# Field-pair products with a learned kernel: half of each add of the two inner-dimension halves moves from GpSimd to an accumulating DMA

### What does this kernel compute?

```python
# r_x: (2048, 32, 64), L0_rec_kernel: (64, 496, 64), both float32
row, col = np.triu_indices(32, k=1)      # 496 pairs of fields
p = x[:, row]
q = x[:, col]
out = jnp.einsum('bni,oni,bno->bn', p, kernel, q)
```

### What was edited?

The two chunks `c` of the sum no longer take the same way. After the first two products of a quad half (`h = 0` and `h = 1` of `c = 0`), GpSimd issues a DMA that reads `prod` at `h = 1, c = 0` and accumulates it onto `h = 0, c = 0`, both in SBUF: 128 partitions of 1024 floats, 4 KB each. After the fourth product GpSimd adds the part `c = 1` itself, 1024 elements in each partition where it was 2048. The matmuls that sum the half wait for both. In the page and in the diff `a` is the index of the two rows of a chunk.

```diff
@@ -63,6 +63,10 @@
     return sum(JOBS[n][0] == "quad" for n, _ in HALVES[:m])
 
 
+def quads_in_buffer_before(m, p):
+    return sum(JOBS[HALVES[i][0]][0] == "quad" for i in range(p, m, PBUF))
+
+
 def x_slot(k):
     return k if k < XSLOTS else k - 2
 
@@ -116,6 +120,7 @@
         added = sem("added")
+        dma_added = [sem(f"products_{p}_added_by_dma") for p in range(PBUF)]
         half_summed = sem("half_summed")
@@ -219,10 +224,13 @@
             for m, (n, b) in enumerate(HALVES):
                 if JOBS[n][0] == "quad":
                     p = m % PBUF
+                    v = prod[:, p].rearrange("p h c a n -> p h c (a n)")
+
+                    pool.wait_ge(prod_ready, chunks_before(m) + 2)
+                    pool.dma_start(v[:, 0, 0], v[:, 1, 0], accum_op=ALU.add).then_inc(dma_added[p], 16)
 
                     pool.wait_ge(prod_ready, chunks_before(m) + 4)
-                    v = prod[:, p].rearrange("p h c a n -> p h (c a n)")
-                    nc.gpsimd.tensor_tensor(v[:, 0], v[:, 0], v[:, 1], ALU.add).then_inc(added, 1)
+                    nc.gpsimd.tensor_tensor(v[:, 0, 1], v[:, 0, 1], v[:, 1, 1], ALU.add).then_inc(added, 1)
@@ -274,6 +282,7 @@
                 if JOBS[n][0] == "quad":
 
+                    pe.wait_ge(dma_added[m % PBUF], 16 * quads_in_buffer_before(m, m % PBUF) + 16)
                     pe.wait_ge(added, quads_before(m) + 1)
                     ones = ones_quad
```

### What did one profiled run look like?

One profiled execution on the slowest core, in us unless ns is written; L12 is line 12 of the kernel. 1 busy time (PEld: TensorE's weight loads), 2 busy tenths in 40 slices (PEclk: granted clock), 3 DMA queues, 4 the chain that ended last, 5 costly groups with the idle time before them and its releaser, 6 DMA issues.

```text
span 615.8 us, 7393 instructions
## 1 busy us (share of the span) xinstructions
PE 592.3 (96%) x3136; PEld 194.7 (32%) x3136; DVE 573.9 (93%) x496; ACT 11.4 (2%) x18; POOL 510.2 (83%) x124
## 2 busy tenths in 40 slices
PE   3999999999999999999999999999999999999997
PEld 1323333333333333333323323332333323333331
DVE  3889999999999989999989989998989989898995
ACT  0000000000000000000000000000000000000000
POOL 0468999999999959999959959995959959595992
PEclk9899999999999999999999999999999999999999
DMA  8999310010500100023050003205004041040000
GB/s 292 406 407 405 129 34 12 15 35 7 169 19 11 37 15 30 10 71 113 10 159 29 31 15 84 95 15 166 14 31 153 27 127 57 22 133 18 1 17 18
DMA packets 22864, 52.90 MB, mean 86 GB/s; under 512 B 2224, under 2 KB 10928, under 8 KB 22832
## 3 DMA queue, kind: packets, MB, share of 16 engines
q1 hardware_dynamic: 20384, 47.98, 22.9%
q10 hardware_dynamic: 2448, 4.46, 1.9%
HBM read 47.97 MB, written 4.46 MB: 85 GB/s over the span
## 4 chain that ended last, share of the span: by engine, by line
DVE 81%; POOL 8%; PE 6%; issue 2%; DMA 1%; POOLq 1%; SPq 0%; ACT 0%; DVEq 0%
DVE prod L320 81%; POOL prod L225 8%; PE tps L236 4%; PE rps L283 3%; DMA xs<-x_t 1%; POOLq L94 1%; SPq L137 0%; SPq L133 0%; ACT sums L198 0%; DVEq L319 0%
## 5 line engine op out<-in xcount | busy, mean ns | idle before, releaser
L225 POOL TENSOR_TENSOR prod<-prod 128x2048 f32<-128x2048 f32 x112 | 509.2, 4546 | 92.9 <-DVE prod L320 84.5
L320 DVE TENSOR_TENSOR prod<-tps,mult 128x1024 f32<-128x1024 f32 x464 | 536.2, 1217 | 23.7 <-PE tps L236 20.3
L236 PE MATMUL tps<-xs,weights 64*128 64x512 f32 x1920 | 450.1, 607 | 9.7 <-DMA xs<-x_t 5.5
L236 PEld LDWEIGHTS tps<-xs,weights 64*128 64x128 f32 x1920 | 169.0, 187 | 291.2 <-issue 206.1
L283 PE MATMUL rps<-prod,ones_quad 128*32 128x512 f32 x896 | 119.3, 604 | 10.7 <-POOL prod L225 10.7
L320 DVE TENSOR_TENSOR prod<-tps,xs 128x1024 f32<-128x1024 f32 x32 | 37.8, 1220 | 13.9 <-DMA xs<-x_t 7.7
L283 PEld LDWEIGHTS rps<-prod,ones_quad 128*32 128x32 f32 x896 | 17.6, 107 | 96.7 <-issue 72.9
L283 PE MATMUL rps<-prod,ones_pair 128*32 128x512 f32 x192 | 25.2, 604 | 0.0
L198 ACT ACTIVATE sums<-rps 128x512 f32<-128x512 f32 x17 | 10.1, 597 | 601.2 <-PE rps L283 601.2
L244 PE MATMUL tps<-xs,weights 64*64 64x512 f32 x128 | 15.6, 602 | 0.0
L283 PEld LDWEIGHTS rps<-prod,ones_pair 128*32 128x32 f32 x192 | 3.9, 108 | 18.0 <-DVE prod L320 14.4
## 6 DMA issues: line engine op xcount, KB each, us to landing
mult<-x_multipliers SPq DMA_DIRECT2D x22, 1024.0 KB, 9.1
xs<-x_t SPq DMA_DIRECT2D x32, 512.0 KB, 14.5
weights<-w_t SPq DMA_DIRECT2D x56, 128.0 KB, 2.1
sums_t<-sums ACTq DMA_DIRECT2D x17, 256.0 KB, 2.0
weights<-w_t SPq DMA_DIRECT2D x12, 64.0 KB, 1.7
```

Source lines behind the costliest of these rows:

```text
L225: nc.gpsimd.tensor_tensor(v[:, 0], v[:, 0], v[:, 1], ALU.add).then_inc(added, 1)
L236: last = nc.tensor.matmul(tps[:, buf, row, :], weights[E * row:E * row + E, slot, 128 * h:128 * h + 128], x_part(row, k, b, c), start=True ...
L320: nc.vector.tensor_tensor(prod[:, m % PBUF, h, c], tps[:, i % TBUF], multiplier(job, h, b, c), ALU.mult).then_inc(prod_ready, 1)
```

### How long did it take before?

| | before |
|---|---|
| median of 3 runs | 619.26 us (617.68 to 619.65) |
| profiled execution, its own time | 617.74 us |
| profiled execution, span | 615.8 us |
| granted TensorE clock, mean | 0.997 |
| PE busy | 592.3 us (96%) |
| DVE busy | 573.9 us (93%) |
| POOL busy | 510.2 us (83%) |
| ACT busy | 11.4 us (2%) |

### Did it help?

New time over old: 1.0416, so slower.

| | before | changed |
|---|---|---|
| median of 4 runs | 619.38 us (617.68 to 619.65) | 643.78 us (642.46 to 645.74) |
| ratio | | 1.0416, 95% interval 1.0387 to 1.0445 |
| profiled span | 615.8 us | 640.5 us |
| DVE busy | 573.9 us (93%) | 573.8 us (90%) |
| POOL busy | 510.2 us (83%) | 362.6 us (57%) |

A forecast was written before the change was run, and what follows sets the result against it. The prediction took VectorE to bound the kernel between changes of job type, at 4.63 us per quad half. With boundaries about unchanged and the load phase costing 9 us, 619 + 9 = 628 us, range 600 to 705 us.

The forecast's parts named there:

- VectorE bounds the quad stretches at 4.63 us a half: Between changes of job type, VectorE's products take 4.63 us per quad half; GpSimd's 4.546 us add fits, so halving wins nothing.
- The add sits on the path at the boundaries between quads and short (pair and diag) jobs: Where short halves follow a quad half, VectorE waits 16.3 us in 13 waits; sums 2.3 us earlier would save about 17 us.
- The DMA lands 6.7 us after the second product: In quad halves, 3.9 us transfer, about 1.8 us fixed and 1 us issue end at T + 4.4 us; boundaries stay about unchanged.
- The load phase costs 9 us: In the first 65 us, accumulations of some 12 us miss TensorE's need, costing some 1 us for each of about 9 halves.
- Outside the first 65 us the 4.63 us period holds: In quad stretches after the first loads, the accumulating DMA leaves the 4.63 us per half unchanged, with no loss counted.
- The rival on the slow side: Over 112 halves, accumulation below 113 GB/s makes DMA set a period of 5.5 us or more: 700 us; slower overall 0.57.
- The rival on the fast side: Accumulation moves its data in 2 us, shares engines well with loads, boundary waits shrink: 605 us; chance of faster overall 0.35.

### Why the prediction had the direction and missed the size

The main cause of the 24.4 us: the accumulating DMAs and the loads share the 16 DMA engines and delay each other. A late load or a late accumulation stops TensorE, and VectorE behind it. With the accumulation kept from the first 20 halves and from the two halves after each later reload of the multiplier, and every load whole, the kernel took 606.9 us, 12 us less than the kernel before (ratio 0.982, interval 0.978 to 0.986), where the change as made took 643.8 us.

- *VectorE bounds the quad stretches at 4.63 us a half, and halving GpSimd's add wins nothing there.* Right. VectorE's busy time stayed at 573.8 us, and undisturbed stretches run at 1.157 us a product before and after.
- *The add sits on the path at the boundaries between quads and short (pair and diag) jobs, 13 of them, 17 us to be won if both parts come 2.3 us earlier.* Right in place, too high in size, by a misreading of the 13 waits: eight of them, of 1.7 us, stand behind a pair or diag job and hang on the add; five, of 0.56 us, stand between the two halves of a pair job and do not. With the change the wait behind a short job fell from 1.7 to 0.56 us, at nine places after 100 us, about 10 us. The 0.56 us that stays is TensorE's own: its matmuls for a short half, with the sum behind them, come every 2.91 us, and VectorE's two products take 2.36 us.
- *The DMA lands 6.7 us after the second product, so at T + 4.4 us, where T is the end of the fourth product; GpSimd's add of the kernel before ended at T + 4.6 us, and the boundaries stay as they are.* Wrong. The accumulation lands 4.8 us after its issue, about T + 2.8 us. The term that was mis-sized is the time on the engines: 3.9 us, counted as three transfers at 406 GB/s, measured 2.73 us. So the boundaries did gain, the 10 us above, which the forecast of 628 us left out.
- *The load phase costs 9 us, because the accumulations land late there.* Right that the phase costs time, wrong in size and for the most part in mechanism. It cost 14.5 us by the trace, and the kernel that starts accumulating only with half 20 took 626.4 us, 17 us less than the change as made. By 84.5 us VectorE had lost 3.6 us, with TensorE waiting for late accumulations as was forecast. The next 10.2 us were a late load: the weights of job 8 stood in the queue behind loads of x that now took longer, landed 25.8 us after their issue, and TensorE waited 9.2 us for them.
- *Outside the first 65 us the 4.63 us period holds, so nothing is lost there.* This is the step that failed, and the largest: 20.3 us of gaps that the prediction put at nothing. The kernel reloads 2 MB of multipliers nine times, eight of them after the first loads (the humps of 95 to 169 GB/s in the GB/s row of the page before). An accumulation holds the engines 2.73 of every 4.63 us, 59%. A reload that took some 7 us alone then keeps them full for 17 us, an accumulation among it lands after 11.5 us, and TensorE, which wants it 9 us after its issue, stands. That slack comes from summing a half two halves later. With the reloads cut to 16 partitions the changed kernel took 623.9 us, 20 us less, and the same cut on the kernel before changed nothing (617.8 us, ratio 1.000), so it is the meeting of the two that costs.
- *The rival on the slow side, accumulation below 113 GB/s and a period of 5.5 us.* It did not happen: they accumulate at 192 GB/s. On average the DMA engines had time enough; beside a burst of loads they had not.
- *The rival on the fast side: a short transfer that shares the engines well with the loads, 605 us.* Its first half came true, as the boundary waits shrank; the sharing did not. Where accumulations were kept away from the loads, the kernel took 606.9 us.

That the direction was right owes much to luck. What the prediction had in view, late accumulations in the load phase (3.6 us) and the waits at the boundaries (10.2 us won), would by these figures have made the kernel 6 to 7 us faster, an estimate. The late weights and the gaps after the reloads, which it did not have, turned the sign.

The account closes: 14.5 + 20.3 - 10.2 = 24.6 us against 24.7 us between the spans. With the late start and the short reloads together the kernel took 607.7 us, 36 us less than with the change as made, near the sum of the two losses, 34.8 us.

That accumulating, and not the extra traffic as such, makes the contention this strong is shown by the same DMA as a plain copy: the same bytes took 1.30 us of engine time in place of 2.73 us, and the kernel took 610.0 us.

The Trainium skill says that each DMA engine takes turns between the queues that have work for it, packet by packet (DMA: Bandwidth & Descriptors, section on queues, rings and completion order). The trace agrees as far as it goes: from 170 to 187 us the accumulation of 0.5 MB and the reload of 2 MB, on different queues, were both under way, and both landed late, after 11.5 and 11.3 us, where an accumulation takes 4.8 us as a rule and the same reload took 8.1 us in the kernel before. The order of the packets themselves was not looked at.

### What carries over to other kernels?

Before a DMA is put into a loop, take what it holds of the engines in each period and then look for every other burst on them, the small humps in the page's DMA and GB/s rows too: what counts is not whether the average fits, but how late one transfer lands while a burst is served, against the slack that the order of the work gives (here 9 us from the issue to TensorE's sum). Count the other direction as well: a load that stands in a queue behind slowed loads can be the first to stop TensorE. A helper that wins only at a few boundaries need not run everywhere; used away from the loads it kept its gain.

### What did the runs show of the hardware that was not expected?

- An accumulating DMA within SBUF, 128 partitions of 4 KB, held the 16 DMA engines for 2.73 us (192 GB/s of its bytes); the plain copy of the same tiles held them for 1.30 us (about 400 GB/s). From issue to landing it was 4.8 against 3.1 us. So accumulation doubled the engine time; why is not shown.
- GpSimd was busy with issuing it for 0.88 us each time, and 0.57 us for the plain copy.
- A stall can have an echo. After TensorE had worked 0.21 us of the 2 us from 182 to 184 us, its granted clock was 0.65 and then 0.50 (the lower level, 1.2 GHz) until 188 us, and the next 16 matmuls took 5.23 us where they take 3.70 us at full clock. The clock was at 0.50 after the wait of 9.2 us for weights too (5.35 us for the next 16), and after the gaps near 414 and 575 us, but it stayed at 1.00 through the gap near 305 us, before which TensorE had stood for 2.79 us. So part of the price of some gaps is the clock.
